# The first attention of an eight-layer kernel, written out over sequences, with the next layer's norm and router inside it

**Trace summary.** One profiled execution on the slowest core, in us unless ns is written; L12 is line 12 of the kernel. 1 busy time (PEld: TensorE's weight loads), 2 busy tenths in 40 slices (PEclk: granted clock), 3 DMA queues, 4 the chain that ended last, 5 costly groups with the idle time before them and its releaser, 6 DMA issues. The chain is left out here.

```text
span 3110.0 us, 44512 instructions
## 1 busy us (share of the span) xinstructions
PE 2814.7 (91%) x14327; PEld 1760.4 (57%) x14354; DVE 1643.1 (53%) x4042; ACT 1511.5 (49%) x3086; POOL 1591.5 (51%) x1622
## 2 busy tenths in 40 slices
PE   6796997896778899767989999999999999999999
PEld 4564996775733344337974444444444444777776
DVE  4436444755368999974335555555555555211112
ACT  3431332332667877622235666666666664433333
POOL 0011775423768999933434555555555554699100
PEclk9898998887999999988989999999999999999999
DMA  5001667101122222243000000000000000000000
GB/s 174 0 24 56 206 206 188 43 1 40 49 82 70 79 75 82 74 122 116 22 12 1 1 0 0 0 0 0 0 0 0 0 1 13 16 8 8 14 7 28
DMA packets 91000, 141.36 MB, mean 45 GB/s; under 512 B 12315, under 2 KB 48038, under 8 KB 90838
## 3 DMA queue, kind: packets, MB, share of 16 engines
q1 hardware_dynamic: 76502, 116.83, 12.1%
q0 software_dynamic: 9728, 19.94, 2.6%
q10 hardware_dynamic: 4608, 2.56, 0.3%
HBM read 122.71 MB, written 24.97 MB: 47 GB/s over the span
## 5 line engine op out<-in xcount | busy, mean ns | idle before, releaser
L1790 POOL TENSOR_TENSOR l3a_p<-l3a_p,l3a_rden 128x512 f32<-128x512 f32 x512 | 521.5, 1040 | 482.2 <-DVE l3a_rden L1826 479.5
L1816 DVE CUSTOM_DVE_ANT_0 l3a_p<-bank,relative_bias 128x512 f32<-128x512 f32 x512 | 333.4, 689 | 211.2 <-PE bank L1965 204.4
L1886 ACT ACTIVATE l3a_p<-l3a_p,l3a_low 128x512 f32<-128x512 f32 x512 | 365.4, 719 | 4.5 <-DVE l3a_low L1816 4.5
L1974 PEld LDWEIGHTS bank<-ident,l3a_p 128*128 128x128 f32 x2048 | 228.5, 141 | 162.5 <-issue 157.9
L2731 POOL TENSOR_TENSOR l2a_dBu<-l2a_du,l2a_bs 128x1024 f32<-128x1024 f32 x128 | 299.1, 2351 | 32.9 <-DVE l2a_h L2974 30.6
L1892 ACT COPY l3a_pT<-bank 128x512 f32<-128x512 f32 x256 | 150.2, 587 | 324.2 <-PE bank L1974 323.8
L2974 DVE TENSOR_TENSOR_SCAN l2a_h<-bank,l2a_dBu 128x1024 f32<-128x1024 f32 x128 | 290.5, 2280 | 9.5 <-ACT bank L2873 8.3
L1559 ACT ACTIVATE l3f_h<-bank,l3f_b 128x512 f32<-128x512 f32 x256 | 175.5, 687 | 244.4 <-PE bank L1667 241.1
L1965 PE MATMUL bank<-l3a_kT,l3a_qT 64*128 64x512 f32 x1024 | 291.3, 645 | 1.2 <-ACT l3a_kT L1877 0.7
L1974 PE MATMUL bank<-ident,l3a_p 128*128 128x128 f32 x2048 | 273.6, 277 | 0.6 <-ACT l3a_pT L1892 0.5
L1676 PEld LDWEIGHTS bank<-l3f_w,l3f_h 128*128 128x128 f32 x2048 | 237.7, 192 | 27.2 <-issue 27.2
(11 more groups left out here) (523 smaller groups left out, 5008.0 us busy)
## 6 DMA issues: line engine op xcount, KB each, us to landing
l2a_bs<-l2a_b_rows SPq DMA_DIRECT2D x128, 256.0 KB, 3.3
l0fe_wi<-in_L_ffn_in_dram SPq DMA_DIRECT2D x40, 516.0 KB, 4.9
l0fe_wo<-in_L_ffn_out_dram SPq DMA_DIRECT2D x40, 320.0 KB, 3.3
by_place<-by_distance SPq DMA_DIRECT2D x16, 512.0 KB, 14.5
relative_bias<-by_place SPq DMA_DIRECT2D x16, 448.0 KB, 11.5
l3f_w<-in_L_ffn_W_dram SPq DMA_DIRECT2D x16, 256.0 KB, 3.1
switch_out<-in_L_ffn_out_dram SPq DMA_DIRECT2D x1, 2560.0 KB, 19.2
switch_in<-in_L_ffn_in_dram SPq DMA_DIRECT2D x1, 2064.0 KB, 14.4
```

The costliest lines, as they stand in the source:

```text
L1790: ins = pool.tensor_tensor(a, a, rden[:, t, h:h + 1].to_broadcast([P, S]), ALU.mult)
L1816: bk.drain(dve.tensor_tensor_reduce(p[u % 2][h][:, t, :], ps(job)[:], bias[:, u % HP * 2 + h, b0:b0 + S], 1.0, 3.0e38, ALU.add, ALU.min, l ...
L1886: ins = act.activation(a, a, ACT.Exp, bias=low[h][:, t:t + 1], scale=-1.0, accum_out=den[:, t, h:h + 1])
L1974: ins = pe.transpose(ps(job)[:, t * P:(t + 1) * P], p[u % 2][h][:, t, kt * P:(kt + 1) * P], chip.ident[:])
```

**Old kernel.**

| what | value |
|---|---|
| time, median of 3 | 3111.35 us |
| profiled execution: its own time, and its span | 3111.72 us, 3110.0 us |
| TensorE matmul busy (PE) | 2814.7 us, 91% of the span |
| VectorE, ScalarE, GpSimd busy | 1643.1, 1511.5, 1591.5 us |
| granted TensorE clock, mean | 0.954 |
| begin of the norm and router stage | 213.7 us |
| last transposed tile of that stage starts | 234.0 us |

**Computes.**

```python
x = x + attn0(layernorm(x))      # the layer that is rewritten
x = x + ffn0(layernorm(x))       # its layernorm and its router move into the layer above

def attn0(x):
    Q, K, V = x @ Wq.T + bq, x @ Wk.T + bk, x @ Wv.T + bv          # 128 columns each, one head
    Q = Q / maximum(norm(Q), 1e-12);  K = K / maximum(norm(K), 1e-12)
    out = softmax(Q @ K.T) @ V                                       # 512 x 512 per sequence
    h = relu(out @ W1.T + b1)                                        # 128
    h = relu(h @ W2.T + b2)                                          # 512
    return h @ W3.T + b3                                             # 128

def ffn0(x):
    logits = x @ router_w                                            # 8 experts, the best two are used
    ...
```

**Patch.** The load stage is gone as a stage of its own. SyncE starts the loads of x by sequence, ScalarE's queue those of the weights, and each consumer waits for what it uses. The loop of two turns of four sequences is replaced by written-out code of B + 2 = 10 steps. In step i TensorE does the scores and the weighing of sequence i, the projection of sequence i + 2, the feed-forward products of sequence i - 1, and the next layer's transposes and router product of sequence i - 2, in an interleaved order. The norms (of both layers) move to GpSimd, with the reciprocal root taken by a power of -0.5 there, where ScalarE took square roots and VectorE reciprocals before. The bias b3 is added to x ahead of the product. The products that only kept TensorE running in the norm and router stage (`keep_running`) are gone with that stage, and `route` reads logits from the core's memory and not from a bank.

The cut diff:

```diff
-def load_stage(chip, x_in, ident_in, before_in, count_in, token_in, rel_bias, onehot_in):
...
-def cosine_attention(chip, w, held, w_scan, features, w_features):
+def cosine_attention(chip, a, w, held, w_scan, features, w_features, xn_rows, logits):
...
             @block.sync
             def _(sp):
+                sp.dma_start(chip.ident[:], a["ident"]).then_inc(ident_loaded, 16)
+                for q in range(B):
+                    sp.dma_start(chip.x[:, cut(q), :], w["x"][q].rearrange("(t p) d -> p t d", p=P)).then_inc(x_loaded[q], 16)
...
                 held.load(sp, w_scan)
                 features.load(sp, w_features)
+                sp.wait_ge(line_stored, 16)
                 prepare_later_layers(chip, sp)
...
+                for q in range(B):
+                    sp.wait_ge(left_ready, q + 1)
+                    rows = xn_rows[1 + q * S:1 + (q + 1) * S, :].rearrange("(t p) d -> p t d", p=P)
+                    sp.dma_start(rows, xn_all[:, cut(q), :]).then_inc(rows_stored, 16)
...
             @block.gpsimd
             def _(pool):
+                def root(q, n):
+                    pool.wait_ge(mv_ready[n], q + 1)
+                    chip.apart(pool)
+                    c.link(pool.tensor_scalar(var[n][:, cut(q)], mv[n][:, cut(q), 1], LN_EPS, 0.0, ALU.add, ALU.add))
+                    c.link(pool.tensor_tensor(rstd[n][:, cut(q)], var[n][:, cut(q)], minus_half[:].to_broadcast([P, TPS]), ALU.pow))
...
+                for i in range(B + 2):
+                    if i >= 2:
+                        root(i - 2, "out")
+                    if i + 1 < B:
+                        invert(i + 1)
+                    if i >= 2:
+                        normalise(i - 2, "out", xn_all[:, cut(i - 2), :], left_ready)
+                    if i + 3 < B:
+                        come(i + 3)
+                        add_bias(i + 3)
+                    if i == 2:
+                        held.prepare(chip, pool)
+                    if i == 3:
+                        features.prepare(pool)
...
             @block.tensor
             def _(pe):
...
+                pe.wait_ge(qkv_loaded, 16 * 6)
+                for q in range(AHEAD):
+                    for t in range(TPS):
+                        project(q, t)
+                turn_q(0)
+                turn_k(0)
+                pe.wait_ge(rest_loaded, 16 * 7)
+                for i in range(B + 2):
+                    if i < B:
+                        scores(i, 0)
+                        scores(i, 1)
+                    if 1 <= i <= B:
+                        turn_o(i - 1)
+                    if i < B:
+                        scores(i, 2)
+                        scores(i, 3)
+                    if i + AHEAD < B:
+                        turn_x(i + AHEAD)
+                    if 1 <= i <= B:
+                        first(i - 1)
+                    if i + AHEAD < B:
+                        project(i + AHEAD, 0)
+                    if i < B:
+                        weigh(i, 0)
+                    if 1 <= i <= B:
+                        second(i - 1, 0)
...
+                    if i < B:
+                        weigh(i, 3)
+                    if i >= 2:
+                        turn_out(i - 2)
+                    if i + 1 < B:
+                        turn_k(i + 1)
+                    if 1 <= i <= B:
+                        third(i - 1)
+                    if i >= 2:
+                        route_out(i - 2)
+                    if i + AHEAD < B:
+                        project(i + AHEAD, 3)
...
-def top2_glu_experts(chip, w, answers):
+def top2_glu_experts(chip, w, answers, xn_rows, logits):
...
-            normalise_and_route(chip, first, L, w["router_w"], turned_out=False, rows_out=xn_rows)
-        picks = route(chip, ctx, L, E8, None, top=2, pick_gates=answers.gates)[1]
+        picks = route(chip, ctx, L, E8, None, raw=logits, top=2, pick_gates=answers.gates)[1]
```

More of the change, by code:

```diff
@@ L159, in prepare_later_layers @@
         sp.dma_start(chip.by_place[h], src).then_inc(chip.biases_placed, 16)
-def load_stage(chip, x_in, ident_in, before_in, count_in, token_in, rel_bias, onehot_in):
+E8 = 8
+def cosine_attention(chip, a, w, held, w_scan, features, w_features, xn_rows, logits):
     nc = chip.nc
[L166 to L205, removed]
@@ L214, in cosine_attention @@
     QK, QKV = 2 * D, 3 * D
+    AHEAD = 2
     ctx = ExitStack()
@@ L217, in cosine_attention @@
         sb = lambda name, shape: chip.sb(ctx, f"l0a_{name}", shape)
-        each = lambda name, shape: [sb(f"{name}{u}", shape) for u in range(W)]
+        ring = lambda name, n, shape: [sb(f"{name}{k}", shape) for k in range(n)]
         sem = lambda name: chip.sem(f"l0a_{name}")
@@ L222, in cosine_attention @@
         b1, b2, b3 = sb("b1", [P, 1]), sb("b2", [P, J]), sb("b3", [P, D])
[L223 to L244, removed]
+        router = sb("router", [P, E8])
+        table, onehot, line = sb("table", [BUCKETS, H3]), sb("onehot", [BUCKETS, SPAN + 1]), sb("line", [H3, SPAN + 1])
@@ new lines, in cosine_attention @@
+        minus_half = sb("minus_half", [P, 1])
+        norms = ("in", "out")
+        stats, mv, minus_mean, var, rstd = ({n: sb(f"{kind}_{n}", shape) for n in norms} for kind, shape in (
+            ("stats", [P, NT, 6]), ("mv", [P, NT, 2]), ("minus_mean", [P, NT]), ("var", [P, NT]), ("rstd", [P, NT])))
+        xn, xnT = ring("xn", 2, [P, TPS, D]), ring("xnT", 2, [P, S])
+        qkv, sq, qk = ring("qkv", 3, [P, TPS, QKV + 1]), sb("sq", [P, TPS, 2, D]), ring("qk", 2, [P, TPS, 2, D])
+        ss, low, inv = (sb(n, [P, B, TPS, 2]) for n in ("ss", "low", "inv"))
@@ new lines, in cosine_attention @@
+        qT, kT, E = ring("qT", 2, [P, S]), ring("kT", 2, [P, S]), ring("E", 2, [P, TPS, S])
+        weighed, rden, o = ring("weighed", 2, [P, TPS, D + 1]), sb("rden", [P, NT]), ring("o", 2, [P, TPS, D])
+        oT, h1, h2 = sb("oT", [P, S]), sb("h1", [P, S]), sb("h2", [P, J, S])
+        xn_all, nT = sb("xn_all", [P, NT, D]), ring("nT", 2, [P, S])
+        order = [(("line", c), c) for c in range(2)] + [(("xT", 0), 4), (("xT", 1), 5)]
+        order += [(("qkv", q, t), t) for q in range(AHEAD) for t in range(TPS)] + [(("qT", 0), 6), (("kT", 0), 7)]
@@ new lines, in cosine_attention @@
+        for i in range(B + 2):
+            now, behind, coming, turning, leaving = i < B, 1 <= i <= B, i + AHEAD < B, i + 1 < B, 2 <= i
+            order += [(("s", i, t), t) for t in range(TPS)] if now else []
+            order += [(("oT", i - 1), 6), (("h1", i - 1), 6)] if behind else []
+            order += [(("xT", i + AHEAD), 7)] + [(("qkv", i + AHEAD, t), 7) for t in range(TPS - 1)] if coming else []
+            order += [(("av", i, t), 4 + t % 2) for t in range(TPS)] if now else []
+            order += [(("h2", i - 1, j), j) for j in range(J)] if behind else []
+            order += [(("qT", i + 1), 6), (("kT", i + 1), 7)] if turning else []
+            order += [(("nT", i - 2), 4)] if leaving else []
+            order += [(("y", i - 1), 6)] if behind else []
+            order += [(("logits", i - 2), 5)] if leaving else []
+            order += [(("qkv", i + AHEAD, TPS - 1), 7)] if coming else []
@@ L255, in cosine_attention @@
[L255 to L260, removed]
+        cut = lambda q: slice(q * TPS, (q + 1) * TPS)
+        ident_loaded, table_loaded, qkv_loaded, rest_loaded, kept_loaded = (
+            sem(n) for n in ("ident_loaded", "table_loaded", "qkv_loaded", "rest_loaded", "kept_loaded"))
@@ new lines, in cosine_attention @@
+        x_loaded = [sem(f"x_loaded{q}") for q in range(B)]
+        lined, line_stored, rows_stored = sem("lined"), sem("line_stored"), sem("rows_stored")
+        mv_ready = {n: sem(f"mv_{n}_ready") for n in norms}
+        xn_ready, left_ready, biased = sem("xn_ready"), sem("left_ready"), sem("biased")
+        sq_ready, ss_ready, inv_ready, qk_ready, o_ready = (sem(n) for n in ("sq_ready", "ss_ready", "inv_ready", "qk_ready", "o_ready"))
+        zeros_ready, half_ready = sem("zeros_ready"), sem("half_ready")
@@ L264, in _ @@
             def _(sp):
[L265 to L270, removed]
@@ new lines, in _ @@
+                pool.wait_ge(half_ready, 1)
+                come(0)
+                come(1)
+                invert(0)
+                come(2)
+                pool.wait_ge(rest_loaded, 16 * 7)
+                for q in range(3):
+                    add_bias(q)
+                for i in range(B + 2):
[12 more added lines that the diff above has]
+                        features.prepare(pool)
@@ L339, in _, with statistics @@
-                c.end()
+                c = Chain(dve, dve_order)
+                def statistics(q, n):
+                    for t in range(q * TPS, (q + 1) * TPS):
+                        ins = dve.bn_stats(stats[n][:, t, :], chip.x[:, t, :])
+                    c.link(ins)
+                    for t in range(q * TPS, (q + 1) * TPS):
+                        ins = dve.bn_aggr(mv[n][:, t, :], stats[n][:, t, :])
```

(260 more changed lines are left out.)

258 lines of the change are left out of this document (82 added, 176 removed).

**Outcome.** New time over old: 0.9893, so faster.

The changed kernel takes 3079.55 us (median of 4 runs, 3073.05 to 3086.65) where the kernel before, measured with it, takes 3111.97 us (median of 4, 3110.55 to 3114.8). The ratio is 0.9893, with a 95% interval of 0.9873 to 0.9913. The profiled execution of the changed kernel took 3079.01 us, its span is 3077.2 us.

The account below looks back on a forecast made before the run. TensorE was taken to bound the first 237 us: a floor of 173 us plus 17 us at the start, 10 us in the tail and 8 us of gaps made 208 us, a gain of 29 us, so 3082 us, range 3070 to 3099.

Parts of the forecast that it names:

- The floor: First 237 us: TensorE's work without the products that only keep it running, 176 us, taken as 173 us.
- 17 us at the start: Start of the stage: sequence 0's chain from x to transposes, two GpSimd powers of 1.03 us included, leaves TensorE without work.
- 10 us in the tail: End of the stage: the last sequence's division, feed-forward, norm and router product leave some 10 us unhidden.
- 8 us of small gaps: Across the new stage: small gaps where one instruction order has to fit four engines, 8 us.
- TensorE should bound each step at about 21 us.: Steps of the new stage: with work of four sequences mixed, TensorE sets the pace, about 21 us a step.
- Nothing behind the stage should change.: Everything after the new stage stays as it was; the stage's gain of 29 us gives 3082 us.
- The way to the other side: New stage: engines' fixed orders block each other, clock falls, 27 us a step, 253 us, total 3127 us; slower chance 0.06.

**Why the prediction was right.**

**The main cause.** The gain is TensorE's idling in the attention and around it, filled. The choice of experts behind the stage, the mark, begins at 207.1 us in place of 237.0 us, 29.9 us earlier. With the mixed order of several sequences' steps alone, loads behind a barrier and the norm and router as a stage of their own as before, it began at 222.4 us, 14.6 us earlier, and TensorE's idling over the attention fell from 25.7 us to 13.6 us at the same 163.4 us of busy time. The prediction named the idling rightly: before, TensorE waited 14.4 us for scaled Q and K and 8.7 us for the second turn's norms. Of the 14.6 us, 1.9 us are weights that landed earlier in that run, and 12.1 us the idling. The norms on GpSimd and b3 added ahead are in that kernel too and were not run apart; but sequence 0, behind whose projections TensorE has little else to do, is still waited for there, 4.0 us for its scaling, which speaks for the work put in between, and not for GpSimd, as what fills the waits. The other half of the 29.9 us comes from the early start (taken out of the changed kernel, 8.8 us are lost at the mark; added to the mixed order alone, 7.0 us are won) and from norm and router inside (8.3 us and 6.5 us in the same two ways).

**The floor, 173 us of work after the filler products are gone.** Too small by 6 us: TensorE is busy for 179.3 us up to 206 us. A part of the products runs at the lower clock, in the tail and at the start: the last 22 us have a granted clock of 0.86 and there the last router products took 1.88 us where those of the other sequences took 0.96 us, and sequence 0's scores took 5.25 us, where half as many took 1.88 us 15 us later. An estimate from all such groups, against the durations of the same products elsewhere, is 5 us at the start and 1.4 us in the tail, about the whole of the miss.

**The idling: 17 us at the start, 10 us in the tail, 8 us of small gaps.** Too large in all three: 14.5 us before the first scores, 8.5 us from 184 us on, and 3.8 us between (1.8 us up to 49 us, 2.0 us in the 135 us behind it). Of the two powers on GpSimd in the start, priced at 1.03 us each, the one on eight columns took 1.66 us. The two misses, 6 us and 8 us, nearly cancel, which is luck: the stage took 206 us and the mark lies at 207.1 us where 208 us were forecast, and the kernel took 3079.55 us where 3082 us were.

**"TensorE should bound each step at about 21 us."** So it is. The additions to x, one a step, start at 64.66, 85.65, 107.77, 128.76 and 149.74 us: 21.0 to 22.1 us apart. The last three, with little or no projection left beside them, follow after 16.7, 16.9 and 12.6 us. VectorE, ScalarE and GpSimd are busy for 57, 58 and 60 of the 135 us in which TensorE has 133.

**"Nothing behind the stage should change."** By the instructions that holds. By the time, the two profiled runs differ by 2.9 us more than the 29.9: the layers from 517.4 to 906.0 us before, the same instructions and the same busy time of TensorE, 302 us, took 384.2 us in place of 388.6, and other stretches give 1.5 us back. I do not count this as a gain of the change: in the profiled runs of the eight kernels, with the change, with parts of it or without, these layers took 383.1 to 395.6 us, the longest of them at a granted clock of 0.83 where the two had 0.86.

**The way to the other side, 27 us a step at a lower clock.** It did not come: from 49 to 184 us the granted clock is 1.00. The orders of the four engines do hold TensorE up in places, by 2.0 us in all there.

**What the experiments corrected of my reading afterwards.** From the two traces I had priced the early start at 13 us, the mixed order at 14 us and norm and router inside at 3 us. The start was worth less (8.8 us), since with late loads both of the first two sequences are normed before TensorE begins, while with early loads it waits for the second one's norm: 11.7 us at the first transposes become 9.0 us at the first scores. Norm and router were worth more (8.3 us), since taking them out moved the last addition to x by 5.5 us only, while from that addition to the mark it is 25.0 us with the stage and its barrier and 11.1 us with the tail inside. The early start put into the old loop of two turns gave 0.2 us while TensorE waited for all weights ahead of the projections, and 6.1 us once it waited only for those of the projections; the total then was 0.9990 of before, with an interval that includes no difference.

**What to carry to other kernels.**

A loop that does each step for a group of sequences can idle its bounding engine once a group wherever a step needs other engines first; read those waits (here 14.4 and 8.7 of 25.7 us of TensorE's idling), and take the idling over the stretch as the bound of what a mixed order can bring (here 12.1 us came back). Price the floor by busy time and the ends, start and tail, by their own chains; here the ends held 23 of the 27 us of idling that were left. An earlier start is worth only what the next wait leaves of it, so move every wait to its first use together with the load.

**What the runs showed of the hardware.**

With the early start in the old loop, a wait of 1.75 us between transposes and projections was followed by projections of 13.49 us; with that wait moved behind them they took 10.58 us. The first two rows are stretches of the kernel with the wait, the third is one of the kernel without it (length, busy time of TensorE with its products, its weight loads, VectorE, ScalarE, GpSimd, granted clock, DMA share, GB/s):

```profile
22.00:28.00 6.00, 5.87 (x9) 3.20 (x10) 2.02 (x4) 0.00 (x0) 4.68 (x8) 1.00 0.73 236
28.00:36.00 8.00, 7.62 (x24) 4.18 (x22) 6.69 (x13) 3.18 (x3) 0.00 (x0) 1.00 1.01 311
21.00:31.40 10.40, 10.40 (x33) 5.83 (x31) 8.37 (x15) 3.77 (x4) 5.81 (x10) 1.00 0.73 239
```

9 records of products in the first 6 us, 24 in the next 8 us, 0.65 and 0.32 us each: the ratio is that of the two levels, 1.2 and 2.4 GHz, though the column of the granted clock says 1.00 for both. The DMA traffic does not explain it: at the same share of 0.73 the third row has 33 records in 10.4 us, 0.32 us each. The Trainium skill, "TensorE: Matmul & The Clock Gate", Part 1, says that the clock's throttled level is the default and that activity lifts it; the durations agree. The same part warns that the clock's events in a trace can be unreliable, which the column here bears out: in that stretch the durations have to be read. The wait is what the two kernels differ by, but it is one run of each, and in their second turns the projections took 11.96 us and 10.89 us with no wait before them in either; that a short wait makes the products behind it slow is therefore not shown.

Where GpSimd scaled rows while VectorE multiplied two operands from the core's memory, GpSimd was slowed. In the changed kernel five of the eight groups of four scalings for the next layer's norm ran beside such products, and took 2.77 to 2.78 us; the three that had none beside them took 1.73 to 1.74 us. One of the five, with VectorE's two products:

```profile
70.90 2.77 POOL L258 TENSOR_SCALAR l0a_xn_all<-x,l0a_minus_mean_out,l0a_rstd_out 128x128 f32<-128x128 f32 x4
70.93 1.29 DVE L337 TENSOR_TENSOR l0a_qk<-l0a_qkv,l0a_inv 128x512 f32<-128x512 f32 x2
```

The Trainium skill, "GPSIMD Engine Reference", Specifications, names the access to that memory as shared with VectorE, with contention where VectorE reads two operands from it; the rows agree. It cost little here: in the 135 us in which most of these scalings lie, TensorE stood idle for 2.0 us in all.
